# Attention scores on one TensorE: both heads' row-maximum products placed early in each score unit

## Chip, cores and metric

The kernel runs on one core of one Trainium2 chip. The metric is device time in microseconds (us), the median of three runs. "Faster" and "slower" are against the kernel before.

## What is computed

One decoder layer in float32 with 16 sequences of 256 tokens and width 128: a recurrent mixing step, cross attention with 16 heads of 64 over 1601 keys, and a mixture of 8 experts, each followed by a layernorm. The change acts in the cross attention, which the reference states as:

```python
q = (x @ Wq + bq).reshape(b, lq, H, D)          # H = 16, D = 64
k = (embeds @ Wk + bk).reshape(b, lk, H, D)     # lk = 1601
v = (embeds @ Wv + bv).reshape(b, lk, H, D)
scores = jnp.einsum('bqhd,bkhd->bhqk', q, k) * SCALE
attn = jax.nn.softmax(scores, axis=-1)
ctx = jnp.einsum('bhqk,bkhd->bqhd', attn, v).reshape(b, lq, AD)
return ctx @ Wo + bo
```

## The kernel before

The heads are taken in pairs, 8 pairs a sequence and 128 in all; each pair is a slot of the program. Head 0 of a pair lies on partitions 0 to 63 and head 1 on 64 to 127, so that their matmuls use different halves of TensorE's rows. In a slot TensorE makes the pair's scores in seven units (unit 0 has the one key of the remainder tile, units 1 to 6 have two key tiles each), then values, keys and queries of later pairs, then the denominators and the products with the values. Queries and keys are split in a high and a low part, so a score tile takes three matmuls of 256 columns beside one that spreads the row shift (512 columns in units 1 to 6). ScalarE takes the exponential of each head's unit; meanwhile VectorE reduces, for the next pair, products of 400 key columns to row maxima, two products (head 1 and head 0) to a unit. All products go through a ring of eight PSUM banks: a product may be written once the product eight places ahead of it in the ring's order has been read by its owner ("act" is ScalarE, "dve" VectorE), and the list `all_fills` is that order.

Of the kernel before, what the change touches and what calls it, by code (L numbers as in the profile page):

```python
# [43 lines left out]
UNITS = 7  # L44
# [10 lines left out]
def value_fills(s):  # L55
    group = s // 2 + 1
    return [("v", group, n) for n in (range(V_FIRST, V_FILLS) if s % 2 else range(V_FIRST))]
# [8 lines left out]
def step_of(b, batches):  # L66

    step = b // 2 + 1
    return step if step < batches // 2 else None


def all_fills(batches):


    fills = []
    put = lambda owner, *key: fills.append((key, owner))
    step = lambda i, *names: [put(STEP_OWNERS[name], name, i) for name in names]

    def maximum(r, unit, h):
        put("dve", "mx", r, *unit, h)  # L80

    step(0, "xt")
    for c in range(4):
        put("dve", "ctx", 0, c)
    step(0, "r", "kk", "vv", "o", "ss")
    for c in range(4):
        put("dve", "k", 0, c)
    for n in range(V_FILLS):
        put("act", "v", 0, n)
    step(0, "x1t")  # L90
    put("dve", "q", 0)
    for unit in MAX_UNITS:
        maximum(0, unit, 1)
        maximum(0, unit, 0)
    for c in range(4):
        put("dve", "k", 1, c)
    put("dve", "q", 1)
    put("dve", "bo", 0)
    for b in range(batches):
        more = b < batches - 1  # L100
        for s in range(SLOTS_A_BATCH):
            r = SLOTS_A_BATCH * b + s
            following, after = s < 7 or more, s < 6 or more
            for i, unit in enumerate(MAX_UNITS):
                if i < UNITS:
                    put("act", "s", r, i, 0)
                if following:
                    maximum(r + 1, unit, 1)
                if i < UNITS:
                    put("act", "s", r, i, 1)  # L110
                if following:
                    maximum(r + 1, unit, 0)
            if s == 5 and step_of(b, batches) and b % 2:
                step(step_of(b, batches), "x1t")
            some = value_fills(s) if after else []
            for i in range(4):
                if i < len(some):
                    put("act", "v", 4 * b + some[i][1], some[i][2])
                if after:
                    put("dve", "k", r + 2, i)  # L120
            if after:
                put("dve", "q", r + 2)
            if s in ROUTE_PAIRS and b:
                put(*ROUTE_PAIRS[s], b - 1)
            if step_of(b, batches) and s != 5:
                step(step_of(b, batches), *STEP_FILLS.get((b % 2, s), ()))
            if r > 0:
                put("act", "den", r - 1)
            put("act", "pv", r)
    put("act", "den", SLOTS_A_BATCH * batches - 1)  # L130
    for qt in range(2):
        put("dve", "out", batches - 1, qt)
    put("act", "x2t", batches - 1)
    put("dve", "logits", batches - 1)
    put("dve", "ranks", batches - 1)
    return fills
# [20 lines left out]
class Ring:  # L157


    def __init__(self, batches):  # L160
        self.fills = all_fills(batches)
        self.place = {key: i for i, (key, _) in enumerate(self.fills)}

        self.tail = self.place[("x2t", batches - 1)]
        self.made, self.freed = [], []
        seen = {of: 0 for of in MAKERS + ("act", "dve")}
        for key, owner in self.fills:
            seen[maker(key)] += 1
            seen[owner] += 1
            self.made.append(seen[maker(key)])  # L170
            self.freed.append(seen[owner])
# [46 lines left out]
def decoder_layer(nc, x, ctx, Wr, Wk, Wv, Wo, decay, ln_w, xWq, xbq, xWk, xbk, xWv, xbv, xWo, xbo,  # L218
# [50 lines left out]
    with ExitStack() as stack:  # L269
# [1253 lines left out]
        def _(pe):  # L1523
# [12 lines left out]
            def banks_of(at, *keys, also=()):  # L1536

                products = [at.find(*key) for key in also]
                for key in keys:
                    products += at.held_by(*key)  # L1540
                for owner, emptied in (("act", ring_act), ("dve", ring_dve)):
                    count = at.emptied(owner, products)
                    if count is not None:
                        pe.wait_ge(emptied, count)
                return [at.bank(*key) for key in keys]

            def bank_of(at, *key):
                return banks_of(at, key)[0]
# [77 lines left out]
            def maximum(at, r, c, qt, h):  # L1626

                bank, = banks_of(at, ("mx", r, c, qt, h), also=[("k", r, 3), ("q", r)] if (c, qt) == (0, 0) else [])
                lanes = slice(h * DH, h * DH + DH)
                mm(ps[:, bank, 0:WID[c]], q_hi[r % 2][lanes, qt * P:qt * P + P],  # L1630
                   k_hi[r % 2][lanes, KEY0[c]:KEY0[c] + WID[c]], start=True, stop=True).then_inc(rows_full[h], 1)

            def score_step(s, h, bank, n, k, step):


                rows = P if k < KT - 1 else KREM
                lanes, cols = slice(h * DH, h * DH + DH), slice(k * P, k * P + rows)
                if step == 0:
                    return mm(ps[0:rows, bank, 0:n * T], shift_w[lanes, 0:rows],  # L1639
                              shift[lanes, None, :].broadcast_to([DH, n, T]), start=True, stop=False)  # L1640
                keys_part = (k_hi, k_hi, k_lo)[step - 1][s % 2]
                query_part = (q_hi, q_lo, q_hi)[step - 1][s % 2]
                return mm(ps[0:rows, bank, n * T:n * T + T], keys_part[lanes, cols], query_part[lanes, :],  # L1643
                          start=False, stop=(step == 3 and (k % 2 == 1 or k == KT - 1)))

            def score_unit(at, s, i, unit):

                tiles = [2 * i - 2, 2 * i - 1] if i else [KT - 1]
                steps = [(len(tiles), tiles[-1], 0)]
                steps += [(n, k, step) for n, k in enumerate(tiles) for step in range(1, 4)]  # L1650

                first, = banks_of(at, ("s", s, i, 0), also=[("k", s, 3), ("q", s)] if i == 0 else [])
                if i == 0:
                    pe.wait_ge(shift_ok, at.n(1, s, 1))
                for at_step, part in enumerate(steps):
                    ahead = score_step(s, 0, first, *part)
                    if at_step == 0:
                        if unit:
                            maximum(at, s + 1, *unit, 1)
                        second = bank_of(at, "s", s, i, 1)  # L1660
                    else:
                        score_step(s, 1, second, *steps[at_step - 1])
                ahead.then_inc(rows_full[0], 1)
                if unit:
                    maximum(at, s + 1, *unit, 0)
                score_step(s, 1, second, *steps[-1]).then_inc(rows_full[1], 1)

            def attend(at, r):
# [76 lines left out]
            def batch(at):  # L1745
                more = at.kind != "last"
                step = step_of(at.b, B)
                for s in range(NJ):
                    following, after = s < NJ - 1 or more, s < NJ - 2 or more
                    part = (at.b % 2, s) if step else None  # L1750
                    for i, unit in enumerate(MAX_UNITS):
                        if i < UNITS:
                            score_unit(at, s, i, unit if following else None)
                        elif following:
                            maximum(at, s + 1, *unit, 1)
                            maximum(at, s + 1, *unit, 0)
# [31 lines left out]
            at = start  # L1788
# [32 lines left out]
            at = end  # L1821
# [107 lines left out]
```

## Time and profile before

| | |
|---|---|
| time, median of 3 (range) | 2688.73 us (2688.66 to 2688.74) |
| the profiled execution: its time, its span | 2689.66 us, 2687.8 us |
| granted TensorE clock over the span | 0.991 of full speed |
| busy: TensorE matmul / weight load | 2632.7 us (98%) / 2265.3 us (84%) |
| busy: VectorE / ScalarE / GpSimd | 2121.5 us (79%) / 1742.3 us (65%) / 2221.2 us (83%) |
| chain that ended last | TensorE 95%, VectorE 2%, GpSimd 1%, issue 1% |

Busy is the time in which an engine has an instruction running, as a share of the span. The chain is followed back from the last instruction to what released each step. Matmul records overlap, since one is shown until its last result has left the array; the distance between two starts tells what one takes in the stream. The two heads' matmuls run side by side, so two records with the same start belong to different heads.

### The profile page before, as it was taken

The numbers are of one execution on the slowest core, as the hardware profiler recorded it, in microseconds if no ns is written. First come the engines' busy times: TensorE is split into PE (matmuls) and PEld (weight loads), VectorE is DVE, ScalarE is ACT, GpSimd is POOL, SyncE is SP. The second block draws the span as 40 slices with busy tenths as digits, with TensorE's granted clock in tenths as the row PEclk, the third lists the DMA queues.
The fourth block names the chain that finished last, engine by engine and source line by source line (L and its number), as shares of the span: only waits on it lengthen the run. The fifth ranks groups of instructions, "written<-read, shape, count | busy, mean of one in ns | idle before, by whom it ended". The sixth has DMA issues, their size and how long they took to land.

```text
span 2687.8 us, 67747 instructions
## 1 busy us (share of the span) xinstructions
PE 2632.7 (98%) x26773; PEld 2265.3 (84%) x26773; DVE 2121.5 (79%) x4217; ACT 1742.3 (65%) x3511; POOL 2221.2 (83%) x1828
## 2 busy tenths in 40 slices
PE   5999999999999999999999999999999999999996
PEld 5888888888888888888888888888888888888874
DVE  5788878887787887888878788888778887777763
ACT  3766766667666676666766667666666666666742
POOL 2888988888888888888888888888888888888855
PEclk7999999999999999999999999999999999999998
DMA  4000100001000000000000010000100000000030
GB/s 103 11 19 8 24 14 14 20 11 24 11 17 17 18 16 15 18 12 21 15 13 18 10 28 10 14 19 11 24 10 17 16 14 18 9 11 10 8 106 26
DMA packets 154862, 53.25 MB, mean 20 GB/s; under 512 B 112049, under 2 KB 152236, under 8 KB 154545
## 3 DMA queue, kind: packets, MB, share of 16 engines
q1 hardware_dynamic: 149376, 45.28, 7.4%
q8 instruction: 211, 3.46, 0.5%
q0 software_dynamic: 2048, 3.64, 0.4%
q14 instruction: 107, 0.87, 0.1%
q10 hardware_dynamic: 3120, 0.01, 0.1%
HBM read 40.76 MB, written 8.72 MB: 18 GB/s over the span
## 4 chain that ended last, share of the span: by engine, by line
PE 95%; DVE 2%; POOL 1%; issue 1%; DMA 0%; ACT 0%; SPq 0%; POOLq 0%; DVEq 0%; ACTq 0%
PE ps L1675 26%; PE ps L1643 22%; PE ps L1639 10%; PE ps L1630 5%; PE ps L1621 4%; PE ps L1622 4%; PE ps L1623 4%; PE ps L1599 3%; PE ps L1601 3%; PE ps L1600 3%; PE ps L1691 3%; PE ps L1715 2%; PE ps L1574 1%; POOL out_dram L821 1%; PE ps L1846 1%
## 5 line engine op out<-in xcount | busy, mean ns | idle before, releaser
L740 POOL TENSOR_TENSOR key_sums<-key_sums,prob_T 65x512 f32<-65x512 f32 x1398 | 1812.2, 1296 | 158.4 <-ACT prob_T L960 0.4
L1205 DVE TENSOR_REDUCE mx<-ps 128x1 f32<-128x400 f32 (+1 forms) x2048 | 1057.7, 569 | 235.1 <-PE ps L1630 189.9
L960 ACT ACTIVATE prob_T<-ps 128x512 f32<-128x512 f32 x1536 | 833.7, 596 | 85.0 <-PE ps L1643 57.1
L1675 PE MATMUL ps<-prob_T,v_sb 128*64 128x256 f32 (+1 forms) x6656 | 740.5, 379 | 0.8 <-ACT prob_T L960 0.8
L1643 PE MATMUL ps<-q_hi,k_hi 64*128 64x256 f32 (+1 forms) x3328 | 729.7, 278 | 0.0
L1643 PE MATMUL ps<-q_lo,k_hi 64*128 64x256 f32 (+1 forms) x3328 | 728.9, 278 | 0.0
L1643 PE MATMUL ps<-q_hi,k_lo 64*128 64x256 f32 (+1 forms) x3328 | 727.5, 277 | 0.0
L1675 PEld LDWEIGHTS ps<-prob_T,v_sb 128*64 128x64 f32 (+1 forms) x6656 | 478.2, 137 | 241.5 <-ACT prob_T L960 1.7
L1643 PEld LDWEIGHTS ps<-q_hi,k_hi 64*128 64x128 f32 (+1 forms) x3328 | 578.3, 181 | 2.1 <-ACT prob_T L960 1.5
L1630 PE MATMUL ps<-k_hi,q_hi 64*128 64x400 f32 (+1 forms) x2048 | 574.1, 351 | 1.2 <-DVE q_lo L1196 1.2
L1639 PE MATMUL ps<-shift,shift_w 64*128 64x512 f32 (+1 forms) x1792 | 553.4, 381 | 3.9 <-ACT shift L931 3.9
L1643 PEld LDWEIGHTS ps<-q_lo,k_hi 64*128 64x128 f32 (+1 forms) x3328 | 554.8, 181 | 0.1
L1643 PEld LDWEIGHTS ps<-q_hi,k_lo 64*128 64x128 f32 (+1 forms) x3328 | 554.2, 181 | 0.0
L1190 DVE SCALAR_TENSOR_TENSOR k_lo<-ps,bk_c,k_hi 128x400 fp32r<-128x400 f32 (+1 forms) x512 | 316.5, 631 | 190.2 <-ACT k_hi L909 189.9
L1630 PEld LDWEIGHTS ps<-k_hi,q_hi 64*128 64x128 f32 x2048 | 362.0, 186 | 2.9 <-issue 1.4
L1639 PEld LDWEIGHTS ps<-shift,shift_w 64*128 64x128 f32 (+1 forms) x1792 | 314.1, 177 | 53.2 <-issue 53.1
L736 POOL TENSOR_TENSOR key_sums<-prob_T 128x512 f32<-128x512 f32 x128 | 165.5, 1293 | 217.7 <-ACT prob_T L960 217.6
L909 ACT ACTIVATE k_hi<-ps,bk_c 128x400 fp32r<-128x400 f32 (+1 forms) x512 | 302.6, 596 | 14.3 <-PE ps L1601 11.4
L941 ACT COPY heads_raw<-ps 128x256 f32<-128x256 f32 x128 | 47.8, 374 | 343.4 <-PE ps L1675 315.2
L925 ACT COPY v_sb<-ps 128x512 f32<-128x512 f32 x384 | 225.7, 588 | 48.3 <-PE ps L1623 18.2
L1621 PE MATMUL ps<-wv_hi,ctx_hi 128*128 128x256 f32 (+1 forms) x832 | 246.4, 296 | 0.1
L1622 PE MATMUL ps<-wv_lo,ctx_hi 128*128 128x256 f32 (+1 forms) x832 | 233.4, 281 | 0.0
(239 smaller groups left out, 3645.9 us busy)
## 6 DMA issues: line engine op xcount, KB each, us to landing
shift_f<-row_shifts SPq DMA_DIRECT2D x256, 64.0 KB
ctx_raw<-in_ctx_dram SPq DMA_DIRECT2D x120, 100.0 KB
row_shifts<-nm_T SPq DMA_DIRECT2D x512, 0.5 KB
prob_T<-in_L_ffn_W_dram SPq DMA_DIRECT2D x12, 256.0 KB, 4.9
slots_in<-no_row SPq DMA_DIRECT2D x1, 2080.0 KB, 14.3
x_in<-in_x_dram SPq DMA_DIRECT2D x8, 256.0 KB, 3.0
out_dram<-x1s SPq DMA_DIRECT2D x16, 128.0 KB, 1.9
v_sb<-slots_in SPq DMA_DIRECT2D x6, 260.0 KB, 3.1
```

The costliest lines, as they stand in the source:

```text
L740: op = nc.gpsimd.tensor_tensor(acc[0:rows, :, :], acc[0:rows, :, :], prob_T[0:rows, :, k, :], ALU.add)
L909: nc.scalar.activation(k_hi[r % 2][:, KEY0[c]:KEY0[c] + WID[c]], ps[:, at.bank("k", r, c), 0:WID[c]], ACT.Identity, bias=bk_c[:, r % NJ:r ...
L925: copy(v_sb[:, g % 2, 2 * n:2 * n + 2, :], src).then_inc(ring_act, 1)
L960: nc.scalar.activation(prob_T[:, h, 2 * i - 2:2 * i, :].rearrange("p k t -> p (k t)"), ps[:, bank, :], ACT.Exp).then_inc(ring_act, 1)
L1190: v.scalar_tensor_tensor(k_lo[r % 2][:, cols], ps[:, at.bank("k", r, c), 0:WID[c]], bk_c[:, r % NJ:r % NJ + 1], k_hi[r % 2][:, cols].bitca ...
L1205: v.tensor_reduce(mx[:, qt, h, c:c + 1], ps[:, at.bank("mx", r, c, qt, h), 0:WID[c]], AX.X, ALU.max).then_inc(ring_dve, 1)
L1621: mm(o, hi[:, cols], wv_hi[:, g0:g0 + 2 * P], start=True, stop=False)
L1622: mm(o, hi[:, cols], wv_lo[:, g0:g0 + 2 * P], start=False, stop=False)
L1630: mm(ps[:, bank, 0:WID[c]], q_hi[r % 2][lanes, qt * P:qt * P + P], k_hi[r % 2][lanes, KEY0[c]:KEY0[c] + WID[c]], start=True, stop=True).th ...
L1639: return mm(ps[0:rows, bank, 0:n * T], shift_w[lanes, 0:rows], shift[lanes, None, :].broadcast_to([DH, n, T]), start=True, stop=False)
L1643: return mm(ps[0:rows, bank, n * T:n * T + T], keys_part[lanes, cols], query_part[lanes, :], start=False, stop=(step == 3 and (k % 2 == 1 ...
L1675: last = mm(ps[h * DH:h * DH + DH, bank, 0:T], v_sb[0:rows, r % NJ // 2 % 2, k, v0 + h * DH:v0 + h * DH + DH], prob_T[0:rows, h, k, :], st ...
```

## The change

Before, a unit's program issues head 1's maximum product after head 0's first matmul, and head 0's maximum product just ahead of head 1's last matmul. After, head 0's maximum product is issued behind head 1's first score matmul, which is also behind head 0's second. No instruction is added or taken away. The ring's order in a unit becomes maximum 1, maximum 0, scores 0, scores 1 instead of scores 0, maximum 1, scores 1, maximum 0, so the products that follow or precede the run of units have other partners eight places away.

```diff
--- before.py
+++ after.py
@@ -102,14 +102,11 @@
             r = SLOTS_A_BATCH * b + s
             following, after = s < 7 or more, s < 6 or more
             for i, unit in enumerate(MAX_UNITS):
-                if i < UNITS:
-                    put("act", "s", r, i, 0)
                 if following:
                     maximum(r + 1, unit, 1)
-                if i < UNITS:
-                    put("act", "s", r, i, 1)
-                if following:
                     maximum(r + 1, unit, 0)
+                for h in range(2 if i < UNITS else 0):
+                    put("act", "s", r, i, h)
             if s == 5 and step_of(b, batches) and b % 2:
                 step(step_of(b, batches), "x1t")
             some = value_fills(s) if after else []
@@ -1660,9 +1657,9 @@
                         second = bank_of(at, "s", s, i, 1)
                     else:
                         score_step(s, 1, second, *steps[at_step - 1])
+                        if unit and at_step == 1:
+                            maximum(at, s + 1, *unit, 0)
                 ahead.then_inc(rows_full[0], 1)
-                if unit:
-                    maximum(at, s + 1, *unit, 0)
                 score_step(s, 1, second, *steps[-1]).then_inc(rows_full[1], 1)
 
             def attend(at, r):
```

Order in which TensorE gets a unit's matmuls (units 1 to 6; 0.n and 1.n are score steps of head 0 and head 1, step 0 is the one of 512 columns):

```
before: 0.0  max1  0.1  1.0  0.2  1.1  0.3  1.2  0.4  1.3  0.5  1.4  0.6  1.5  max0  1.6
after:  0.0  max1  0.1  1.0  max0  0.2  1.1  0.3  1.2  0.4  1.3  0.5  1.4  0.6  1.5  1.6
```

## Rows read from the trace of the kernel before

**Rows 1.** Timeline of TensorE, units 1 to 3 of one slot: start us, length us.

```profile
1313.42 0.39 PE L1639 MATMUL ps<-shift,shift_w 64*128 64x512 f32 x1
...
1314.13 0.34 PE L1630 MATMUL ps<-k_hi,q_hi 64*128 64x400 f32 x1
...
1314.31 0.40 PE L1639 MATMUL ps<-shift,shift_w 64*128 64x512 f32 x1
...
1315.45 0.39 PE L1639 MATMUL ps<-shift,shift_w 64*128 64x512 f32 x1
...
1315.68 0.39 PE L1639 MATMUL ps<-shift,shift_w 64*128 64x512 f32 x1
```

**Rows 2.** Timeline of ScalarE in the same stretch: the exponentials of units 1 to 3.

```profile
1314.39 3.35 ACT L960 ACTIVATE prob_T<-ps 128x512 f32<-128x512 f32 x6 [0.45 <-PE ps L1643]
```

**Rows 3.** Waits of the whole span: us in total, times, longest us.

```profile
ACT heads_raw L941 <- DVE heads_T L1245: 28.2, 8, 6.8
...
PEld ps L1621 <- ACT prob_T L960: 4.6, 23, 0.2
```

## The prediction

> TensorE bounds the kernel here. The two heads' matmuls run side by side, and head 0's unit takes 1.14 us (1314.31 to 1315.45), without a gap: 0.18 for the 400-column product, about 0.24 for the 512-column one and 0.12 for each of six others [rows 1].
>
> Nothing is added or removed, so only waits can move the time. I take it that matmuls start in program order. Then head 0's early product keeps head 1's next step waiting behind head 0's step, once per slot: head 1 ends some 0.12 us behind head 0 instead of 0.06, about 0.07 x 128 = 9 us (estimate).
>
> ScalarE is a second, tight loop. Its exponentials take 3.35 / 6 = 0.56 us, 1.12 a unit. Unit 1's began 0.26 after head 0's scores ended (1314.13) and were both done at 1314.39 + 1.12 = 1315.51; unit 3's head 1 took that bank at 1315.68: slack 0.17 [rows 1, 2]. With head 0's product ahead of its scores, they end 0.18 later, while head 1's first matmul moves only 0.06: the slack falls to about 0.05, less than a signal probably takes, which I put at 0.01 us in each of some 4 units a slot, 5 us. Unit 1's head 1 now also takes the bank of the product with the values. In the 8 slots where ScalarE's read of it waited for VectorE, up to 0.6 us each is lost, 4 us. Against that, the value products no longer wait for head 1's exponential of unit 5: minus 4.6 [rows 3]. VectorE gets head 0's product earlier, but nothing waits for its maxima.
>
> Sum: 9 + 5 + 4 - 5 = 13; since the order of starts is an assumption, I take 10 of the 13, which gives 2698.5 us.
>
> The strongest way to the other side: if the halves are not held in program order and the values' wait was in truth semaphore-bound in most slots (0.1 us x 120), the time is 2680 us.
>
> I predict 2698.5 us, range 2684 to 2716, with chances 0.12 faster, 0.30 same, 0.58 slower.

## The result

| | before | after |
|---|---|---|
| time, median | 2688.69 us (2686.48 to 2688.74, 4 runs) | 2726.2 us (2725.93 to 2727.97, 4 runs) |
| span of the profiled execution | 2687.8 us | 2724.1 us |
| chain that ended last | TensorE 95%, ScalarE 0% | TensorE 93%, ScalarE 1% |

The change makes the kernel 1.44% slower: the ratio is 1.0144 with a 95% interval of 1.0129 to 1.0158, 37.5 us. The forecast was 2698.5 us with a range up to 2716.

The groups of VectorE, ScalarE and TensorE that answer to the change (busy us, mean ns of one, idle us just before them), first before:

```profile
L1205 DVE TENSOR_REDUCE mx<-ps 128x1 f32<-128x400 f32 (+1 forms) x2048 | 1057.7, 569 | 235.1 <-PE ps L1630 189.9
L960 ACT ACTIVATE prob_T<-ps 128x512 f32<-128x512 f32 x1536 | 833.7, 596 | 85.0 <-PE ps L1643 57.1
...
L1643 PEld LDWEIGHTS ps<-q_hi,k_hi 64*128 64x128 f32 (+1 forms) x3328 | 578.3, 181 | 2.1 <-ACT prob_T L960 1.5
```

and after:

```profile
L1202 DVE TENSOR_REDUCE mx<-ps 128x1 f32<-128x400 f32 (+1 forms) x2048 | 1046.2, 568 | 261.8 <-PE ps L1627 237.8
L957 ACT ACTIVATE prob_T<-ps 128x512 f32<-128x512 f32 x1536 | 833.0, 596 | 124.1 <-PE ps L1640 108.5
...
L1640 PEld LDWEIGHTS ps<-q_hi,k_hi 64*128 64x128 f32 (+1 forms) x3328 | 462.6, 181 | 43.4 <-ACT prob_T L957 16.7
```

The record of an exponential is still 596 ns long, but ScalarE now idles 124.1 us ahead of them (85.0 before), and TensorE's weight loads for scores now wait for exponentials. Both engines wait more, and for each other. The waits of the whole span (total us, times, longest), with the two that answer to [rows 3]:

```profile
ACT prob_T L957 <- PE ps L1640: 108.5, 383, 0.8
...
ACT heads_raw L938 <- DVE heads_T L1242: 26.8, 8, 6.2
...
PEld ps L1618 <- ACT prob_T L957: 20.4, 103, 0.2
PEld ps L1640 <- ACT prob_T L957: 16.7, 102, 0.3
```

The last line is new: before, such a wait of a score's load was seen 6 times, 1.5 us in all.

From TensorE's timeline one can measure each slot's score stage, from unit 0's first matmul to the first matmul of what follows. Over the 128 slots:

| kernel | stage, median us | stages, sum us | rest of the slots, sum us |
|---|---|---|---|
| before | 7.78 | 1000.3 | 1521.0 |
| after | 8.07 | 1036.6 | 1522.3 |

All of the loss lies in the score stage, and it is spread evenly: 112 of the 128 slots lost 0.26 to 0.31 us each. It falls on two units. From head 0's first matmul of a unit to that of the next, the median over the slots went from 1.13 to 1.27 us for unit 3 and from 1.12 to 1.27 for unit 5; units 1, 2 and 4 stayed at 1.12 to 1.14. TensorE's timeline of one such slot after, units 1 to 5 (start us, length us; the 512-column rows are a head's first matmul of a unit), which answers to [rows 1]:

```profile
1348.11 0.39 PE L1636 MATMUL ps<-shift,shift_w 64*128 64x512 f32 x1
...
1349.23 0.39 PE L1636 MATMUL ps<-shift,shift_w 64*128 64x512 f32 x1
...
1350.36 0.39 PE L1636 MATMUL ps<-shift,shift_w 64*128 64x512 f32 x1
...
1350.63 0.18 PEld L1640 LDWEIGHTS ps<-q_hi,k_hi 64*128 64x128 f32 x1
1350.63 0.38 PE L1640 MATMUL ps<-q_hi,k_hi 64*128 64x256 f32 x1
1350.63 0.18 PEld L1636 LDWEIGHTS ps<-shift,shift_w 64*128 64x128 f32 x1
1350.63 0.49 PE L1636 MATMUL ps<-shift,shift_w 64*128 64x512 f32 x1
...
1351.62 0.39 PE L1636 MATMUL ps<-shift,shift_w 64*128 64x512 f32 x1
...
1352.73 0.39 PE L1636 MATMUL ps<-shift,shift_w 64*128 64x512 f32 x1
...
1353.01 0.18 PEld L1640 LDWEIGHTS ps<-q_hi,k_hi 64*128 64x128 f32 x1 [0.15 <-ACT prob_T L957]
1353.02 0.38 PE L1640 MATMUL ps<-q_hi,k_hi 64*128 64x256 f32 x1
```

Head 0's units start 1.12, 1.13, 1.26 and 1.11 us apart: every second unit is about 0.13 late (1.14 and 1.12 before, for units 2 and 3). In unit 3, which began at 1350.36 and is the long one, the load for head 0's second matmul starts at 1350.63, 0.27 after the unit; in unit 2 it starts with the unit, at 1349.23. ScalarE in the same stretch, against [rows 2]:

```profile
1349.49 2.21 ACT L957 ACTIVATE prob_T<-ps 128x512 f32<-128x512 f32 x4 [0.45 <-PE ps L1640]
1351.88 2.20 ACT L957 ACTIVATE prob_T<-ps 128x512 f32<-128x512 f32 x4 [0.18 <-PE ps L1640]
1354.28 2.22 ACT L957 ACTIVATE prob_T<-ps 128x512 f32<-128x512 f32 x4 [0.20 <-PE ps L1640]
```

Unit 1's two exponentials end at 1349.49 + 2.21 / 2 = 1350.60, and TensorE's load starts at 1350.63: it waited for them. Unit 1's exponentials began 1.38 us after the unit (1348.11 to 1349.49); before, it was 1.20 (1313.19 to 1314.39), so they are later by the 0.18 of the product put ahead of them. Four exponentials, then 0.18 idle, then four: a period of 2.39 us for two units, where TensorE alone needs 2.27.

### The profile page after: what moved, and what is told of

Its sections match the earlier page's. It is cut to its first block, busy times and chain, and to the rows that moved or that the text cites. A ratio compares the mean times of both kernels' runs of the same rounds, so it can differ in the third digit from the quotient of the medians.

```text
span 2724.1 us, 67795 instructions
## 1 busy us (share of the span) xinstructions
PE 2667.3 (98%) x26773; PEld 2261.2 (83%) x26773; DVE 2095.9 (77%) x4217; ACT 1739.2 (64%) x3511; POOL 2219.1 (81%) x1828
## 4 chain that ended last, share of the span: by engine, by line
PE 93%; DVE 3%; issue 1%; POOL 1%; ACT 1%; DMA 0%; SPq 0%; POOLq 0%; DVEq 0%; ACTq 0%
PE ps L1672 25%; PE ps L1640 23%; PE ps L1636 10%; PE ps L1627 5%; PE ps L1618 4%; PE ps L1619 4%; PE ps L1620 4%; PE ps L1596 3%; PE ps L1598 3%; PE ps L1597 3%; PE ps L1688 3%; PE ps L1712 2%; PE ps L1571 1%; POOL out_dram L818 1%; PE ps L1843 1%
## 5 line engine op out<-in xcount | busy, mean ns | idle before, releaser
L1202 DVE TENSOR_REDUCE mx<-ps 128x1 f32<-128x400 f32 (+1 forms) x2048 | 1046.2, 568 | 261.8 <-PE ps L1627 237.8
L957 ACT ACTIVATE prob_T<-ps 128x512 f32<-128x512 f32 x1536 | 833.0, 596 | 124.1 <-PE ps L1640 108.5
L1640 PE MATMUL ps<-q_hi,k_hi 64*128 64x256 f32 (+1 forms) x3328 | 739.2, 286 | 2.4 <-ACT heads_raw L938 2.4
L1627 PE MATMUL ps<-k_hi,q_hi 64*128 64x400 f32 (+1 forms) x2048 | 635.3, 350 | 1.2 <-DVE q_lo L1193 1.2
L1636 PE MATMUL ps<-shift,shift_w 64*128 64x512 f32 (+1 forms) x1792 | 592.6, 394 | 4.5 <-ACT shift L928 4.5
L1640 PE MATMUL ps<-q_lo,k_hi 64*128 64x256 f32 (+1 forms) x3328 | 547.9, 277 | 0.0
L1640 PE MATMUL ps<-q_hi,k_lo 64*128 64x256 f32 (+1 forms) x3328 | 547.5, 277 | 0.0
L1640 PEld LDWEIGHTS ps<-q_hi,k_hi 64*128 64x128 f32 (+1 forms) x3328 | 462.6, 181 | 43.4 <-ACT prob_T L957 16.7
L1640 PEld LDWEIGHTS ps<-q_lo,k_hi 64*128 64x128 f32 (+1 forms) x3328 | 444.4, 180 | 0.1
L1640 PEld LDWEIGHTS ps<-q_hi,k_lo 64*128 64x128 f32 (+1 forms) x3328 | 387.2, 180 | 0.0
```

Source lines behind the costliest of these rows:

```text
L957: nc.scalar.activation(prob_T[:, h, 2 * i - 2:2 * i, :].rearrange("p k t -> p (k t)"), ps[:, bank, :], ACT.Exp).then_inc(ring_act, 1)
L1202: v.tensor_reduce(mx[:, qt, h, c:c + 1], ps[:, at.bank("mx", r, c, qt, h), 0:WID[c]], AX.X, ALU.max).then_inc(ring_dve, 1)
```

## The experiments

Three theories. A: ScalarE's loop. A unit's head 1 takes the bank that the exponential of head 1 two units earlier must free; with head 0's scores ending later, that exponential ends too late. B: the order of the heads, two matmuls of head 0 in a row, costs time on TensorE. C: the maximum products' banks, which are needed earlier, and the ring's new partners. Ratios are against the kernel before, run beside each: 2687.24 us for the first four kernels below, 2686.99 for the two with alternation.

**Head 1's bank asked for one matmul later**, with TensorE's matmuls in the order of the change.

```diff
                     if at_step == 0:
                         if unit:
                             maximum(at, s + 1, *unit, 1)
-                        second = bank_of(at, "s", s, i, 1)
                     else:
+                        if at_step == 1:
+                            second = bank_of(at, "s", s, i, 1)
                         score_step(s, 1, second, *steps[at_step - 1])
```

> The changed kernel, but TensorE asks for the bank of head 1's scores one matmul later: behind head 0's second matmul, directly ahead of head 1's first, instead of ahead of head 0's second. Theory A (ScalarE's loop): head 0's scores end 0.18 us later because head 0's maximum product now lies ahead of them, ScalarE starts its two exponentials that much later, and two units on TensorE stalls about 0.13 us at this bank, twice a slot. The loop has 2.41 us against 2.27 for two units; with the later request it shrinks by about 0.12, so the stall nearly goes: about 2697 us, range 2692 to 2705. Theory B (order of the heads: two matmuls of one head in a row leave the other half of the array idle): the order is unchanged, so the time stays at 2720 to 2728.

Measured: 2714.11 us, ratio 1.01 (1.0084 to 1.0117). B's "unchanged" fails, since 12 of the change's 2726.2 us came back by moving a wait alone. A's number fails too: 27 us are left where 10 were expected. The loop did shrink; ScalarE's timeline of one slot has all twelve exponentials without a pause:

```profile
1344.96 6.76 ACT L957 ACTIVATE prob_T<-ps 128x512 f32<-128x512 f32 x12 [0.45 <-PE ps L1640]
```

But the stage's median is 7.96 us, still 0.18 above before. In one slot head 0's units started at 1324.82, 1327.08 and 1329.37 (units 1, 3, 5), 2.26 and 2.29 apart, and unit 6's head 1 began 0.34 after head 0 (0.23 before). So the later request moved part of the stall from both heads to head 1 alone; the exponentials are still what it waits for. In the slot of the line above, eight of the twelve, up to unit 4's, had ended at 1344.96 + 6.76 x 8 / 12 = 1349.47, and unit 6's head 1 takes that bank with this load:

```profile
1349.49 0.18 PEld L1636 LDWEIGHTS ps<-shift,shift_w 64*128 64x128 f32 x1
1349.59 0.40 PE L1636 MATMUL ps<-shift,shift_w 64*128 64x512 f32 x1
```

**Shorter exponentials on the changed kernel**: from the second sequence on, those of units 1 to 6 cover 384 of 512 columns, so that a quarter of these probabilities is left out.

```diff
+                        n = 512 if at.kind == "first" else 384
-                        nc.scalar.activation(prob_T[:, h, 2 * i - 2:2 * i, :].rearrange("p k t -> p (k t)"),
-                                             ps[:, bank, :], ACT.Exp).then_inc(ring_act, 1)
+                        nc.scalar.activation(prob_T[:, h, 2 * i - 2:2 * i, :].rearrange("p k t -> p (k t)")[:, 0:n],
+                                             ps[:, bank, 0:n], ACT.Exp).then_inc(ring_act, 1)
```

> The changed kernel, but from the second sequence on each exponential of units 1 to 6 covers 384 of its 512 columns (the other quarter of the probabilities keeps old values, so that part of the softmax is left out). TensorE's work and order are those of the changed kernel. Theory A: two exponentials become about 0.18 us shorter, the loop falls from 2.41 to about 2.23, under the 2.27 of two units: the stalls go in 120 of 128 slots, about 2694 us, range 2688 to 2702. Theory B: 2720 to 2728, since TensorE's order is what costs.

Measured: 2692.26 us, ratio 1.0022 (1.0013 to 1.0032), with TensorE's program untouched. Of the 39 us between 2687.24 and the change's 2726.2, 34 are gone. ScalarE now pauses after each pair, so it is no longer what anyone waits for:

```profile
1319.56 0.88 ACT L958 ACTIVATE prob_T<-ps 128x384 f32<-128x384 f32 x2 [0.24 <-PE ps L1641]
1320.68 0.88 ACT L958 ACTIVATE prob_T<-ps 128x384 f32<-128x384 f32 x2 [0.25 <-PE ps L1641]
```

Pairs begin 1.12 apart. The run holds its own control: in the first sequence the exponentials are full, and its slots 1 to 3 and 5 to 7 take 0.28 to 0.30 us more than the median of 7.79.

**Shorter exponentials on the kernel before**, the same edit as a control.

> Control: the kernel before with the same shortened exponentials (384 of 512 columns from the second sequence on, part of the softmax left out). Theory A: the kernel before has no stall at this bank, since the matmul is on time although its weight load waits, so shorter exponentials win nothing there: 2684 to 2689 us. If it falls by 15 us or more, short exponentials help elsewhere and the run with the change says little.

Measured: 2684.39 us, ratio 0.9993 (0.9983 to 1.0002). The median stage stays at 7.78. So the edit is worth 34 us with the change and 3, which the interval does not tell from nothing, without it; the difference, 31 us, is what the change makes of ScalarE's exponentials.

**Head 0's product one matmul ahead of the end of its scores**, so nearly where it was before.

```diff
-                        if unit and at_step == 1:
+                        if unit and at_step == len(steps) - 2:
                             maximum(at, s + 1, *unit, 0)
```

> The changed kernel, but head 0's maximum product stands ahead of head 0's last score matmul, one matmul earlier than in the kernel before and four score steps later than in the change. Theory A: the product still delays the end of head 0's scores by 0.18 us, so the stall is the same, only its request point is relaxed by nothing: 2720 to 2728 us. A third theory, C (what costs is that VectorE or the ring has to free the maximum product's bank two thirds of a unit earlier): the product is back near the tail, so nearly all is won back, 2688 to 2698. Theory B: two matmuls of head 0 still stand in a row, near 2726.

Measured: 2728.09 us, ratio 1.0153 (1.0137 to 1.017), stage median 8.08. C's first half fails: with the product's bank needed about as late as before, nothing is won back. The ring's order is that of the change here, so the run says nothing about C's new partners; the run with shorter exponentials, which has them too, leaves them at most the 8 us by which it is above its control. The two places tried, one and five of head 0's score matmuls ahead of the end of its scores, cost the same within 2 us, and the place behind them, as before, costs nothing. ScalarE shows the same period:

```profile
1313.03 2.21 ACT L957 ACTIVATE prob_T<-ps 128x512 f32<-128x512 f32 x4 [0.46 <-PE ps L1640]
1315.43 2.22 ACT L957 ACTIVATE prob_T<-ps 128x512 f32<-128x512 f32 x4 [0.18 <-PE ps L1640]
```

**Strict alternation of the heads**, with the shorter exponentials and then with full ones.

```diff
                 for at_step, part in enumerate(steps):
+                    if at_step > 1:
+                        score_step(s, 1, second, *steps[at_step - 1])
                     ahead = score_step(s, 0, first, *part)
+                    if at_step > 1:
+                        continue
                     if at_step == 0:
```

> The changed kernel with the shortened exponentials (384 of 512 columns from the second sequence on, part of the softmax left out), and from the third score step on head 1's matmul is issued ahead of head 0's, so that the heads alternate strictly through the whole unit although head 0's maximum product stays early. It takes the ScalarE stall away and asks where the 8 us between the change with short exponentials (2692.3) and the kernel before with short exponentials (2684.4) come from. Theory B as the small term (matmuls start in program order, so the two matmuls of head 0 in a row make head 1 wait 0.06 to 0.07 us once a slot): it goes with the alternation, 2683 to 2688 us. Theory C (the ring's new partners: the bank of the product with the values for unit 1's head 1, and the like): it stays, 2690 to 2694.

> The changed kernel with the strict alternation from the third score step on, and full exponentials. Head 0's scores end as late as in the change, so theory A keeps the stall of about 0.13 us twice a slot; only the small term of head 1's delay can go: 2716 to 2724 us. If the order of the heads were the main cause (theory B as the main one), it would fall to 2688 to 2698.

Measured: 2692.9 us (ratio 1.0023, 1.0013 to 1.0033) beside 2692.26 without the alternation, and 2726.37 us (ratio 1.0147, 1.013 to 1.0164) beside 2726.2. Both are unchanged. Both forecasts of a gain of some us missed: there was no small term of B to win. The trace tells why. After the change the program has, behind head 0's maximum product, head 0's `q_lo,k_hi` step and then head 1's `q_hi,k_hi` step. TensorE's timeline of the changed kernel:

```profile
1349.58 0.34 PE L1627 MATMUL ps<-k_hi,q_hi 64*128 64x400 f32 x1
...
1349.71 0.28 PE L1640 MATMUL ps<-q_hi,k_hi 64*128 64x256 f32 x1
...
1349.77 0.33 PE L1640 MATMUL ps<-q_lo,k_hi 64*128 64x256 f32 x2
```

and of the one with strict alternation:

```profile
1350.52 0.34 PE L1627 MATMUL ps<-k_hi,q_hi 64*128 64x400 f32 x1
1350.64 0.28 PE L1640 MATMUL ps<-q_hi,k_hi 64*128 64x256 f32 x1
1350.70 0.33 PE L1640 MATMUL ps<-q_lo,k_hi 64*128 64x256 f32 x2
```

Both show head 1's `q_hi,k_hi` step 0.06 ahead of head 0's `q_lo,k_hi` step, in the first against the program's order.

What is left between the two kernels with shorter exponentials, 8 us, lies in few slots: the first sequence with its full exponentials (slots 1 to 3 and 5 to 7, 1.6 us, theory A again), slot 0 with 1.6 us, and, with about 5 us, slots 4, 20, 36 and so on to 100, where a bank is freed late (theory C as a small term). Slot 0's part can't be put down to the change: its stage took 10.55 us in the profiled execution before, 7.89 after, and from 7.80 to 9.45 in those of the other kernels. Slot 36 of the changed kernel, where the bank is freed late:

```profile
785.74 0.39 PE L1636 MATMUL ps<-shift,shift_w 64*128 64x512 f32 x1
785.79 0.34 PE L1627 MATMUL ps<-k_hi,q_hi 64*128 64x400 f32 x1
786.45 0.38 PE L1640 MATMUL ps<-q_hi,k_hi 64*128 64x256 f32 x1 [0.32 <-ACT heads_raw L938]
```

Unit 1 stands still for about 0.5 us, until ScalarE has copied the product with the values out of the bank that unit 1's head 1 now uses. ScalarE in turn had waited for VectorE:

```profile
786.03 0.37 ACT L938 COPY heads_raw<-ps 128x256 f32<-128x256 f32 x1 [2.89 <-DVE heads_T L1242]
```

## Why the prediction was wrong

The direction was right; the size was not: 2698.5 us was forecast, 2726.2 measured, outside the range of 2684 to 2716. The loop through ScalarE was named, but charged 5 us where it cost 31 to 37.

**Main cause: the loop between TensorE's scores and ScalarE's exponentials, nearly all of the 37.5 us.** A bank for head 1's scores is free only when ScalarE has finished head 1's exponential of two units earlier. With head 0's maximum product ahead of its last score matmul, head 0's scores end 0.18 us later, ScalarE starts that much later (1.38 us after the start of the unit where it was 1.20), and TensorE stands about 0.14 us at this bank in two units of each slot, units 3 and 5. Over the 128 slots the median score stage went from 7.78 to 8.07 us, 0.29 x 128 = 37 us. With the exponentials cut to 384 of 512 columns and TensorE's program untouched, the changed kernel took 2692.26 us, 34 us less than with full ones; the same cut made the kernel before only 3 us faster (2684.39 beside 2687.24). So by this run 34 - 3 = 31 us hang on ScalarE's exponentials, and the first sequence, which kept its full ones, still lost 0.28 to 0.30 us in a slot. With head 0's maximum product directly ahead of head 0's last score matmul instead of five of its score matmuls ahead of the end, the time was 2728.09 us: of these two places neither is better, both being ahead of the end of head 0's scores.

**The slack, the step that failed.** The prediction named this loop, put the slack, the time for which the bank lies free before TensorE needs it, at 0.17 us before and 0.05 after, and charged 5 us: 0.01 us in each of four units a slot. It measured the slack to the start of head 1's first matmul. But the program asks for that bank earlier, ahead of head 0's second matmul, and that matmul's weights are loaded only then. The loads of the kernel before show it, in the unit whose head 0 starts at 1315.45:

```profile
1315.53 0.18 PEld L1643 LDWEIGHTS ps<-q_hi,k_hi 64*128 64x128 f32 x1
1315.53 0.18 PEld L1639 LDWEIGHTS ps<-shift,shift_w 64*128 64x128 f32 x1
```

The load already waited 0.08 there for the exponentials that ended at 1315.51, and the matmuls at 1315.68 were on time only because the unit's first matmul, 512 columns, hid it. In the changed kernel a unit that starts at 1351.62 gets these loads at 1351.75 and has its matmuls at 1351.85, still on time, 0.10 later:

```profile
1351.75 0.18 PEld L1640 LDWEIGHTS ps<-q_hi,k_hi 64*128 64x128 f32 x1
...
1351.85 0.29 PE L1640 MATMUL ps<-q_hi,k_hi 64*128 64x256 f32 x1
```

In the unit that starts at 1350.36 the matmuls were due at 1350.60, 0.24 after the first one. Their loads are released at 1350.63. The matmuls' records begin there too, but are 0.10 longer than usual, and the product that starts 0.11 behind head 0's matmul elsewhere starts at 1350.85; so they began at about 1350.74, 0.11 after the load. So the slack was about 0.15 - 0.11 = 0.04 us, and the new order took 0.18 from it: 0.14 late, as measured, not 0.01. The 0.06 by which head 1's first matmul was to move did not show either: in units 1 to 6 it starts 0.22 to 0.24 after head 0's before, and 0.23 to 0.24 after wherever it is not late (medians), and the wait for its bank holds head 0 as well. With the bank asked for one matmul later and nothing else changed, 12 us came back (2714.11 us). That is less than the 29 expected of it: head 1's first matmul still waited for the same exponentials, and in unit 6 it began 0.34 us after head 0's instead of 0.24 (medians).

**Head 1 held behind head 0 by the program's order, 9 us forecast: about nothing.** With exponentials of 384 columns the median stage was 7.79 us with the change and 7.78 without. The changed kernel with its heads' score matmuls in strict alternation took 2726.37 us beside 2726.2 with full exponentials, and 2692.9 beside 2692.26 with the shorter ones. In the trace of the change head 1's `q_hi,k_hi` matmul starts at 1349.71 and head 0's `q_lo,k_hi`, which stands before it in the program, at 1349.77. The Trainium skill, "PSUM — Partial Sum Buffer", section "Engine vs sequencer instructions", says that matmuls start and complete in program order; the starts measured here differ, for matmuls in different halves of the rows. For the weight loads the Trainium skill, "TensorE: Matmul & The Clock Gate", section "The mechanism", says that a load whose rows do not conflict is pulled ahead of matmuls in flight. The trace agrees with that: head 1's load starts at 1349.48, ahead of head 0's maximum product at 1349.58 and of the load for head 0's `q_lo,k_hi` at 1349.59, both earlier in the program. That the loads' order is what lets the matmuls start so is not shown.

```profile
1349.48 0.18 PEld L1640 LDWEIGHTS ps<-q_hi,k_hi 64*128 64x128 f32 x1
1349.59 0.31 PEld L1640 LDWEIGHTS ps<-q_lo,k_hi 64*128 64x128 f32 x2
```

**The bank of the product with the values, 4 us forecast: about 3 us.** In one slot of sixteen (4, 20, 36 and so on to 100) ScalarE reads this product late, since it waited for VectorE, and the stage lay 0.1 to 0.4 us over the median before and 0.55 to 0.84 after, in sum 1.4 against 4.4 us over these seven slots. With the shorter exponentials the same seven slots cost about 5 us more with the change than without. This step was right in its mechanism and near in its size; the eighth wait of this kind, at the end of the kernel, lies behind the last scores and cost nothing. (The two terms, 37 and 3, are 40 us against 36.3 in the sum of the stages; slot 0 makes up most of the difference: it lay 2.8 us over the median in the profiled execution before and not after, and why it varies stays open.)

**The values' wait on head 1's exponential, -4.6 us forecast: nothing.** The first load of the value products pauses 0.2 us in 119 slots in each of the three kernels compared here:

```profile
L1621 PEld LDWEIGHTS ps<-wv_hi,ctx_hi 128*128 128x128 f32 (+1 forms) x832 | 152.8, 184 | 23.9 <-issue 19.3 <-ACT prob_T L960 4.6
L1618 PEld LDWEIGHTS ps<-wv_hi,ctx_hi 128*128 128x128 f32 (+1 forms) x832 | 153.2, 184 | 23.6 <-ACT prob_T L957 20.4 <-issue 3.2
L1619 PEld LDWEIGHTS ps<-wv_hi,ctx_hi 128*128 128x128 f32 (+1 forms) x832 | 152.9, 184 | 23.8 <-issue 21.1 <-ACT prob_T L958 2.8
```

The lines are those before, after, and of the change with exponentials of 384 columns. Only what the pause is put down to moves between them; its sum stays at 23.6 to 23.9 us, also where ScalarE is done early. So there was nothing to win, and ScalarE was not its cause.

**VectorE gets its product earlier and nobody gains: right as far as it shows.** No stage became shorter, and VectorE's idle time ahead of the maxima rose from 235.1 to 261.8 us.

## What to carry to other kernels

Where two engines run at nearly one pace through a ring of banks (1.13 us against 1.12 here), compute the loop: from the point at which the bank is *asked for*, through the end of the products, the other engine's work and back. Work put ahead of the product that the other engine waits for lengthens that loop by its full duration, here 0.18 us, even if it leaves no gap on TensorE; behind that product it cost nothing here. Read the slack at the weight load's start, not at the matmul's: a load that starts late in its unit, while the matmul is still on time, as the one 0.08 us late here, says that the slack is nearly used up.

## What the hardware showed

- Matmuls in different halves of the array's rows did not start in program order: head 1's at 1349.71, head 0's, which is earlier in the program, at 1349.77. Exchanging the two heads' steps in the program changed the time by 0.2 us (2726.2 and 2726.37).
- A wait for head 1's bank held head 0's matmul behind it in the program too: head 0's load started 0.27 us after its unit, and with the wait one matmul further on 12 us came back.
- Weight loads released 0.15 us (before) and 0.10 us (after) ahead of their matmuls left these on time; one released 0.03 us after its matmul was due made it 0.14 late, 0.11 behind the load.
